# Another order for the opening of an eight-core cross-attention kernel

**Profile.** How to read it: one execution, slowest core, us unless ns; L and a number is a source line. 1 busy time by engine, 2 the same in 40 slices (tenths; PEclk the granted TensorE clock), 3 DMA queues, 4 the chain that set the end, 5 groups by cost and what they waited for, 6 DMA issues and landing times.

```text
span 212.6 us, 6963 instructions; the slowest of 8 cores (204.7 to 212.6 us)
## 1 busy us (share of the span) xinstructions
PE 188.4 (89%) x2776; PEld 158.1 (74%) x2776; DVE 146.6 (69%) x275; ACT 122.1 (57%) x403; POOL 59.8 (28%) x114
## 2 busy tenths in 40 slices
PE   7469999999499999999999999799979869998970
PEld 6458888967377888888888787578878758776660
DVE  1225576982679999958686699746845987897434
ACT  2226831122265979985734357698715747999810
POOL 2004093000002342322222030633220363557601
PEclk9757999999799999999999999999999966999997
DMA  5799098667966985398999364798485449865200
GB/s 157 168 258 179 14 336 318 192 195 187 358 196 201 240 191 117 106 260 235 312 313 303 117 200 125 211 283 248 114 211 133 103 104 211 205 167 134 59 28 25
DMA packets 65435, 39.94 MB, mean 188 GB/s; under 512 B 35436, under 2 KB 56188, under 8 KB 65404
## 3 DMA queue, kind: packets, MB, share of 16 engines
q1 hardware_dynamic: 65404, 39.51, 68.0%
HBM read 22.19 MB, written 17.30 MB: 186 GB/s over the span
## 4 chain that ended last, share of the span: by engine, by line
PE 63%; DVE 8%; issue 8%; DMA 7%; ACT 6%; POOL 3%; SPq 2%; POOLq 0%; DVEq 0%; ACTq 0%
PE psum L868 14%; PE psum L870 12%; PE psum L869 11%; PE psum L1009 6%; PE psum L1034 6%; PE psum L1022 5%; ACT prob L611 4%; DMA kT<-in_w_q 4%; PE psum L960 4%; PE psum L892 3%; DMA val_dram<-val_out 3%; POOL prob L526 2%; DVE prob L801 2%; DVE prob L796 2%; PE psum L953 1%
## 5 line engine op out<-in xcount | busy, mean ns | idle before, releaser
L611 ACT ACTIVATE prob<-prob,shift 128x128 f32<-128x128 f32 x128 | 49.6, 394 | 6.0 <-POOL shift L533 6.0
L743 DVE TENSOR_SCALAR qT<-psum,u1s 128x512 f32<-128x512 f32 x32 | 34.4, 1122 | 5.7 <-PE psum L870 5.4
L526 POOL TENSOR_TENSOR prob<-prob,weight 128x512 f32<-128x512 f32 x32 | 33.3, 1040 | 2.5
L583 ACT ACTIVATE kT<-psum 128x512 f32<-128x512 f32 x32 | 19.1, 597 | 25.2 <-PE psum L870 24.3
L796 DVE TENSOR_TENSOR prob<-psum,pos_in 128x512 f32<-128x512 f32 x32 | 22.0, 687 | 11.0 <-PE psum L1009 9.0
L521 POOL TENSOR_TENSOR weight<-inverse,mask_i 128x4 f32<-128x4 f32 x32 | 6.4, 199 | 71.1 <-DVE inverse L813 70.8
L726 DVE TENSOR_TENSOR pos_out<-psum,u2r 128x320 f32<-128x320 f32 (+3 forms) x32 | 18.8, 590 | 10.3 <-PE psum L870 5.5
L1009 PEld LDWEIGHTS psum<-kT,qT 64*64 64x64 f32 x1024 | 18.6, 139 | 9.5 <-issue 5.8
L1034 PE MATMUL psum<-probT,val_in 128*64 128x64 f32 x512 | 22.5, 232 | 3.5 <-issue 2.1
L611 ACT ACTIVATION_READ_ACCUMULATOR prob<-prob,shift 128x1 f32 x128 | 24.7, 193 | 0.0
L1009 PE MATMUL psum<-kT,qT 64*64 64x64 f32 x1024 | 23.1, 230 | 1.7 <-DVE prob L796 1.7
(11 more groups left out here) (93 smaller groups left out, 352.3 us busy)
## 6 DMA issues: line engine op xcount, KB each, us to landing
pos_dram<-pos_out SPq DMA_DIRECT2D x32, 256.0 KB, 3.1
val_dram<-val_out SPq DMA_DIRECT2D x32, 256.0 KB, 4.1
pos_in<-pos_dram SPq DMA_DIRECT2D x32, 256.0 KB, 5.0
val_in<-val_dram SPq DMA_DIRECT2D x32, 256.0 KB, 4.8
h_tok<-in_h SPq DMA_DIRECT2D x2, 512.0 KB, 6.9
mlp<-in_mlp_w SPq DMA_DIRECT2D x2, 512.0 KB, 14.2
x_tok<-in_x SPq DMA_DIRECT2D x2, 256.0 KB, 3.5
att<-in_w_r SPq DMA_DIRECT2D x1, 512.0 KB, 4.6
```

What stands on the lines that cost most here:

```text
L526: nc.gpsimd.tensor_tensor(p, p, weight[:, g % 4, :].unsqueeze(2).to_broadcast([128, GP, TOT]), ALU.mult).then_inc(prob_done, 1)
L611: last_exp = nc.scalar.activation(e, e, ACT.Exp, bias=shift[:, g % 4, p:p + 1], scale=EXP_SCALE, accum_out=total[:, g % 4, p:p + 1])
L743: last = nc.vector.tensor_scalar(query_cols(g, c), ps.rearrange("k (q s b) -> k q s b", q=2, s=XR), SHRINK, u1s[:, n + 1:n + 2], ALU.mult, ...
```

**Starting point.**

| what | value |
|---|---|
| profiled execution, its own time | 214.47 us |
| its span on the slowest core (core 5) | 212.6 us |
| spans of the eight cores | 204.7 to 212.6 us |
| TensorE matmul busy | 188.4 us (89%) |
| VectorE busy | 146.6 us (69%) |
| ScalarE busy | 122.1 us (57%) |
| GpSimd busy | 59.8 us (28%) |
| DMA moved | 39.94 MB, mean 188 GB/s |
| chain that ended last | PE 63%, DVE 8%, issue 8%, DMA 7%, ACT 6% |

**Reference program.**

```python
h = jnp.concatenate([mem, x], axis=1)          # x, mem: (128, 64, 128) f32
q = (x @ w_q).reshape(b, nh, seg_len, d)       # reshape, not transpose: nh=16, d=64
k = (h @ w_k).reshape(b, nh, total, d)
v = (h @ w_v).reshape(b, nh, total, d)
r = (R[-total:] @ w_r).reshape(1, nh, total, d)
ac = jnp.einsum('bhid,bhjd->bhij', q + u1, k)
bd = jnp.einsum('bhid,bhjd->bhij', q + u2, r)
bd = bd[:, :, i_idx, shift_idx]                # relative shift by row
s = jnp.where(causal, ac + bd, 0.0) / d ** 0.5
p = softmax(jnp.where(s == 0.0, -inf, s)) * att_mask[:, None, :, None]
y = (p @ v).reshape(b, seg_len, nh * d) @ mlp_w + x
return layernorm(y) * ln_gamma + ln_beta
```

**Modification.** The prologue has three more slots (8 to 21 in place of 11 to 21) and another order of jobs: folds first, then the 16 positions in pairs with the first eight queries between them, two values, and only then the keys. Half of the queries (odd ones) are evicted by ScalarE in place of VectorE. w_q is loaded third, ahead of w_r; w_v comes ahead of w_k. mlp_w (with beta and gamma behind it) leaves the opening and is loaded in four pieces of each half at slots 7 to 10 of the first head. The splits of w_q are done by halves of the columns and come first; w_k's high part moves from VectorE to ScalarE. Six values in place of eight stand ahead of slot 16, so ten in place of eight are done in slots 16 and 17.

```diff
-    SETUP = 11
+    SETUP = 8
+    MLP_SLOT, MLP_STEPS = FIRST + 1, 4
...
-    TOKEN_SLOT = SETUP + 3
+    TOKEN_SLOT = SETUP + 6
...
-        slots[SETUP + 1] += TOKENS[:2] + FOLD[:2] + first[:1] + FOLD[2:3] + first[1:2] + FOLD[3:] + first[2:at_start]
-        rest = first[at_start:]
-        for k, job in enumerate(POS):
-            slots[SETUP + 2].append(job)
-            if k % 4 == 3 and rest:
-                slots[SETUP + 2].append(rest.pop(0))
-        slots[SETUP + 3] += rest + values[:EARLY_VALUES]
-        slots[SETUP + 4] += values[EARLY_VALUES:MID_VALUES]
+        slots[SETUP + 1] += FOLD + q[:2]
+        slots[SETUP + 2] += pairs[0] + q[2:3] + pairs[1] + q[3:4] + TOKENS[:2]
+        slots[SETUP + 3] += pairs[2] + q[4:5] + pairs[3] + q[5:6] + pairs[4] + q[6:7]
+        slots[SETUP + 4] += pairs[5] + q[7:8] + pairs[6] + values[:1] + pairs[7] + values[1:2]
+        slots[SETUP + 5] += first[:4] + values[2:3]
+        slots[SETUP + 6] += first[4:] + values[3:4]
+        slots[SETUP + 7] += values[4:MID_VALUES]
...
             sp.dma_start(R_tok, R).then_inc(R_loaded, 16)
             sp.dma_start(x_tok[:, :], rows(x_rows, 0, XR * MODEL)).then_inc(x_loaded, 16)
+            sp.dma_start(wq_raw, w_q).then_inc(wq_loaded, 16)
             sp.dma_start(wr_raw, w_r).then_inc(wr_loaded, 16)
...
             sp.dma_start(h_tok[:, :], rows(h_rows, 0, HR * MODEL)).then_inc(h_loaded, 16)
-            sp.dma_start(wq_raw, w_q).then_inc(wq_loaded, 16)
+            sp.dma_start(wv_raw, w_v).then_inc(wv_loaded, 16)
             sp.dma_start(wk_raw, w_k).then_inc(wk_loaded, 16)
-            sp.dma_start(wv_raw, w_v).then_inc(wv_loaded, 16)
-            for z in range(2):
-                sp.dma_start(mlp[HALF * z:HALF * (z + 1), :, :], mlp_w.rearrange("(a d) m -> d a m", d=D)).then_inc(mlp_loaded, 16)
...
+            def load_late_weights(step):
+                a = slice(step * NB // MLP_STEPS, (step + 1) * NB // MLP_STEPS)
+                for z in range(2):
+                    sp.dma_start(mlp[HALF * z:HALF * (z + 1), a, :],
+                                 mlp_w.rearrange("(a d) m -> d a m", d=D)[:, a, :]).then_inc(mlp_loaded, 16)
...
+                    if n == 0 and 0 <= i - MLP_SLOT < MLP_STEPS:
+                        load_late_weights(i - MLP_SLOT)
...
+                    if kind == "query_act":
+                        g, c = what
+                        last = nc.scalar.activation(query_cols(g, c), ps.rearrange("k (q s b) -> k q s b", q=2, s=XR),
+                                                    ACT.Identity, bias=u1s[:, n + 1:n + 2], scale=SHRINK)
...
@@ TensorE, before the prologue's slots
+            pe.wait_ge(wq_loaded, 16)
+            for c in range(NC):
+                last = nc.tensor.transpose(psum[:, c // 4, 128 * (c % 4):128 * (c % 4 + 1)], wq_raw[:, 128 * c:128 * (c + 1)], ident[:, :])
+            last.then_inc(wqT_done, 1)
             pe.wait_ge(RT_copied, 1)
             pe.wait_ge(wr_loaded, 16)
             for b in range(NB):
                 last = nc.tensor.matmul(r_products[:, NR * b:NR * (b + 1)], wr_raw[:, D * b:D * (b + 1)], RT, start=True, stop=True)
             last.then_inc(r_done, 1)
-            pe.wait_ge(wq_loaded, 16)
-            for c in range(NC):
-                last = nc.tensor.transpose(psum[:, c // 4, 128 * (c % 4):128 * (c % 4 + 1)], wq_raw[:, 128 * c:128 * (c + 1)], ident[:, :])
-            last.then_inc(wqT_done, 1)
```

More of the change, by code:

```diff
@@ L53, in xattn_program @@
     LATE_VALUES = 8
-    EARLY_VALUES, MID_VALUES = 4, 8
+    MID_VALUES = 6
     def mixed(jobs, others, every):
@@ L69, in prologue_slots @@
         values = [("val_dve" if k % 2 else kind, what) for k, (kind, what) in enumerate(VAL)]
-        at_start = 4
-        first, second = sorted(KEYS[0]), KEYS[1]
+        first, second = sorted(KEYS[0])[:NC], KEYS[1]
+        q = [("query_act" if c % 2 else "query", (0, c)) for c in range(NC)]
+        pairs = [POS[2 * k:2 * k + 2] for k in range(8)]
         slots[SETUP] += TOKENS[2:]
-        slots[SETUP + 1] += TOKENS[:2] + FOLD[:2] + first[:1] + FOLD[2:3] + first[1:2] + FOLD[3:] + first[2:at_start]
-        rest = first[at_start:]
-        for k, job in enumerate(POS):
-            slots[SETUP + 2].append(job)
-            if k % 4 == 3 and rest:
-                slots[SETUP + 2].append(rest.pop(0))
-        slots[SETUP + 3] += rest + values[:EARLY_VALUES]
-        slots[SETUP + 4] += values[EARLY_VALUES:MID_VALUES]
+        slots[SETUP + 1] += FOLD + q[:2]
[5 more added lines that the diff above has]
+        slots[SETUP + 7] += values[4:MID_VALUES]
         spread(slots, values[MID_VALUES:], range(GROUPS, GROUPS + VALUE_LAG))
@@ L116, in xattn_program @@
     PROLOGUE, BODY, LAST = prologue_slots(), head_slots(False), head_slots(True)
-    ON_ACT = ("tokens", "fold", "val", "key")
+    ON_ACT = ("tokens", "fold", "val", "key", "query_act")
     ON_DVE = ("tokens", "fold", "pos", "val_dve", "query", "part", "set")
@@ L333, in in_key_order, with twice, repeated @@
             return tile.rearrange("m (c e d) -> m c e d", e=2, c=NC)
-        def twice(tile, k):
-            return tile.rearrange("m (a r d) -> m a r d", r=2, d=D)[:, :, k, :]
+        def twice(tile, part):
+            return tile.rearrange("m (a r d) -> m a r d", r=2, d=D)[:, NB // 2 * part:NB // 2 * (part + 1), :, :]
+        def repeated(tile, part):
+            blocks = tile.rearrange("m (a d) -> m a d", d=D)[:, NB // 2 * part:NB // 2 * (part + 1), :]
+            return blocks.unsqueeze(2).to_broadcast([128, NB // 2, 2, D])
         def by_half(tile):
@@ L397, in _ @@
             sp.dma_start(h_tok[:, :], rows(h_rows, 0, HR * MODEL)).then_inc(h_loaded, 16)
-            sp.dma_start(wq_raw, w_q).then_inc(wq_loaded, 16)
+            sp.dma_start(wv_raw, w_v).then_inc(wv_loaded, 16)
             sp.dma_start(wk_raw, w_k).then_inc(wk_loaded, 16)
-            sp.dma_start(wv_raw, w_v).then_inc(wv_loaded, 16)
-            for z in range(2):
-                sp.dma_start(mlp[HALF * z:HALF * (z + 1), :, :], mlp_w.rearrange("(a d) m -> d a m", d=D)).then_inc(mlp_loaded, 16)
-            sp.dma_start(beta_b[:, :], beta.partition_broadcast(128)).then_inc(beta_loaded, 16)
-            sp.dma_start(gamma_b[:, :], gamma.partition_broadcast(128)).then_inc(beta_loaded, 16)
+            def load_late_weights(step):
[3 more added lines that the diff above has]
+                                 mlp_w.rearrange("(a d) m -> d a m", d=D)[:, a, :]).then_inc(mlp_loaded, 16)
+                if step == MLP_STEPS - 1:
+                    sp.dma_start(beta_b[:, :], beta.partition_broadcast(128)).then_inc(beta_loaded, 16)
+                    sp.dma_start(gamma_b[:, :], gamma.partition_broadcast(128)).then_inc(beta_loaded, 16)
             def store_jobs(n, slots, jobs):
@@ L502, in _ @@
             nc.gpsimd.memset(minus_scale[:, :], -EXP_SCALE).then_inc(pool_fills, 1)
+            for part in range(2):
+                pool.wait_ge(wq_high, part + 1)
+                nc.gpsimd.tensor_tensor(twice(wq_lo[:, :], part), repeated(wq_raw, part), twice(wq_hi[:, :].bitcast(F32), part),
+                                        ALU.subtract).then_inc(wq_split, 1)
+            pool.wait_ge(wv_high, 1)
+            nc.gpsimd.tensor_tensor(wv_lo[:, :], wv_raw, wv_hi[:, :].bitcast(F32), ALU.subtract).then_inc(wv_split, 1)
             pool.wait_ge(wk_high, 1)
@@ L506, in _ @@
                                     ALU.subtract).then_inc(wk_split, 1)
[L507 to L512, removed]
             pool.wait_ge(small_copied, 1)
@@ L637, in _ @@
             block_program(-1, range(SETUP, SETUP + 1))
+            act.wait_ge(wq_loaded, 16)
+            for part in range(2):
+                nc.scalar.activation(twice(wq_hi[:, :], part), repeated(wq_raw, part), ACT.Copy).then_inc(wq_high, 1)
+            act.wait_ge(wqT_done, 1)
+            nc.scalar.activation(wqT[:, 0:4, :], psum[:, 0, :].rearrange("k (c m) -> k c m", c=4), ACT.Copy).then_inc(wqT_copied, 1)
             act.wait_ge(r_done, 1)
@@ L643, in _ @@
             last.then_inc(r_copied, 1)
-            act.wait_ge(wqT_done, 1)
-            nc.scalar.activation(wqT[:, 0:4, :], psum[:, 0, :].rearrange("k (c m) -> k c m", c=4), ACT.Copy).then_inc(wqT_copied, 1)
             act.wait_ge(small_done, 1)
@@ L655, in _ @@
             last.then_inc(small_copied, 1)
-            block_program(-1, range(SETUP + 1, SETUP + 2))
-            for k in range(2):
-                nc.scalar.activation(twice(wq_hi[:, :], k), wq_raw.rearrange("m (a d) -> m a d", d=D), ACT.Copy).then_inc(wq_high, 1)
+            act.wait_ge(small_copied, 1)
+            block_program(-1, range(SETUP + 1, SETUP + 3))
             act.wait_ge(wv_loaded, 16)
             nc.scalar.activation(wv_hi[:, :], wv_raw, ACT.Copy).then_inc(wv_high, 1)
-            block_program(-1, range(SETUP + 2, FIRST + GROUPS))
+            block_program(-1, range(SETUP + 3, SETUP + 4))
+            act.wait_ge(wk_loaded, 16)
```

(12 more changed lines are left out.)

**Outcome.** Run time went up by 6.0%.

The changed kernel takes 227.2 us (median; 226.18 to 228.05) against 215.59 us before: 1.0596 times as long, 95% interval 1.0441 to 1.075. It is slower, where 210.2 us was forecast. The profiled execution took 226.18 us, with a span of 224.4 us on its slowest core, core 4. A time is a median over a kernel's runs, while a ratio and its interval compare only runs in the faster of the chip's two states, so the two differ a little (one run of the changed kernel at 235.13 us, in the slower state, is in neither).

What follows compares the result with a forecast made beforehand. The prediction took TensorE to bound the kernel, busy for 188 of 212.6 us. It summed 215.4 - 5.2 (folds sooner) + 0.5 (VectorE's pace) - 0.5 (stall) = 210.2 us, 8 in 10 between 206.5 and 213.8.

Steps and rivals of the forecast that it cites:

- The pieces of mlp_w in the first head ... I count nothing: First head: late mlp_w pieces take transfer time where buffers are loaded two slots ahead; counted as 0 us.
- The forecast's own rival: Positions and first head: TensorE waits some 3 us at four-bank ring, late mlp_w delays loads 2 to 3; 216 us, no own chance.
- The start of the folds: Opening: with w_q loaded ahead of w_r, folds start near 11.4 us in place of 16.65; 5.2 us gained.
- All on the path: After the opening: the whole 5.2 us shortens the kernel, since the work behind is the same and TensorE-bound.
- The stall where the first scores wait for their positions: First scores: stall of 1.84 us on VectorE, then 2.67 on TensorE, moves earlier with little change; 0.5 us taken off.
- The 0.5 us given back for VectorE's pace with the positions: Positions and queries: per cycle VectorE needs 3.5 us against TensorE's 3.8, so close that 0.5 us is added.

Runs made afterwards that it cites:

- fillers: Changed kernel with mlp_w, beta and gamma loaded in the opening, plus 14 unused 128-column matmuls in TensorE's waits for w_q, w_r and r's copies: 217.66 us.

**Why the prediction was wrong.**

The main cause of the slowdown is the late load of mlp_w, beta and gamma. With these loads put back into the opening the changed kernel took 219.3 us in place of 227.2, and the kernel before took 224.8 us in place of 214.7 with this one part of the change alone.

- **"The pieces of mlp_w in the first head ... I count nothing": this is the step that failed most.** The reason given was that buffers are loaded two slots ahead. That protects loads, but the store of positions has a ring of four buffers that VectorE must wait for, and in that stretch of the first head the DMA engines of core 2 were at 0.95 to 1.02 of their time before the change. With the late load, VectorE waited 10.1 us in place of 1.6 for stores on core 2, and TensorE waited for VectorE. From the tenth to the fourteenth group of the first head (groups 9 to 13, counted from 0) the median core took 38.5 us in place of 29.7. TensorE idled there for 2.9 to 7.2 us on the eight cores (0.0 to 0.6 before), which is most of that loss; its mean granted clock fell from 1.00 to between 0.87 and 0.95, and the share of this was not isolated. The forecast's own rival named a hold-up of loads, at 2 to 3 us; VectorE waited for stores, and the late load cost 8 to 10.
- **How the cost divides.** With only beta and gamma (128 KB) back in the opening the kernel took 222.0 us, and groups 9 to 13 took 33.6 us, so the two, loaded into every partition, are a large part. The first half of mlp_w, issued before those groups, cost little: groups 2 to 9 took 29.1 us against 28.7. With the late loads issued from ScalarE's queue most of the loss stayed: groups 9 to 13 took 35.5 us, and the kernel 223.5. The Trainium skill, "DMA: Bandwidth & Descriptors", section "Issuing engines are not separate DMA queues", says that DMAs from any issuer run on the same 16 engines and that a second issuer saves issue time alone. This trace agrees as to the engines, which stood at 0.96 of their time on core 2 while TensorE idled. Whether the 3.0 us less in that stretch come from issue time, from order in the queue or from the other moment of the loads stays open.
- **The start of the folds (the products of w_q with r, which open the main work), 5.2 us sooner: it was 2.9 us by the median of the cores, 17.0 to 14.1.** The load of w_q, taken to land at 6.3 us, landed at 6.0 to 8.2, and that of w_r, taken at 8.6, at 8.0 to 9.8. On the three cores that had w_q by 6.5 us the products of w_r and R (the r products) ran in 2.0 us, as forecast, and the folds began at 11.3 to 11.7 us, against 11.4 forecast. On the other five these products took 3.6 us, and the folds began at 14.0 to 14.6. On core 4 the granted clock was 0.50 from 10 to 18 us, the lower level of 1.2 GHz, after waits for w_q and w_r. With unused matmuls in these waits all cores took 2.0 us. The Trainium skill, "TensorE: Matmul & The Clock Gate", Part 1, says that the clock follows how busy the engine has lately been; the trace with fillers agrees. The forecast took the 2.01 us of one core; in that same trace of the kernel before, three of the eight cores had already taken 3.6 us. The folds, counted as unchanged work, were slower too: 6.3 us on core 4, and 3.7 with the unused matmuls on core 0.
- **"All on the path": most of it was not.** Scores began 2.5 us sooner, of which by an estimate 1.4 are two values put off to later slots (TensorE takes 0.70 us for each in the trace before). The first addition, which needs positions back from DRAM, came only 0.7 us sooner: their load stood in the queue behind a value's store and the second head's tokens. With that load put first, and mlp_w early, it came 5.4 us sooner than with mlp_w early alone, and the kernel took 216.2 us in place of 219.3, with intervals that overlap.
- **The stall where the first scores wait for their positions, of which 0.5 us was to go: it grew.** VectorE waited 3.8 to 5.8 us for the first positions on the eight cores, in place of 1.3 to 2.9, and the first addition of scores and the third lay 14.4 us apart in place of 11.5. The trace of core 4 also shows ScalarE waiting 4.6 us for a value buffer, with ten values behind slot 16 on six buffers; that the ten values are the reason was argued, not isolated.
- **The 0.5 us given back for VectorE's pace with the positions: the size met by luck.** From the first position to the first scores TensorE idled for 0.47 us on every core, but in a wait for ScalarE's copy of tokens. It did not wait for VectorE there. (ScalarE took the odd queries ahead of the first scores alone, four of the kernel's 32.)

Still open is the last 0.7% (216.2 against 214.7 us) with mlp_w early and the load of positions first. In that trace the first addition comes 5.1 us sooner than before the change, and 3.9 us of this are gone again two groups later, where ScalarE and VectorE wait for value buffers.

**What to carry to other kernels.**

Before moving a transfer to a "quiet" stage, read the DMA share of that very stretch beside the compute engines' busy time, and ask what waits for stores as well as for loads: here a load whose second half fell where the DMA engines of one core stood at 0.95 to 1.02 cost 8 to 10 us, while in the opening it put off the first addition of scores by 1.0 us at most (53.0 us with it early and 52.0 with it late; 52.7 and 52.6 in the old order). What is won at the head of a chain counts only at the next thing that the chain waits for; here that was a load in a queue, and its place in the queue was worth some 3 us by the medians. A duration is read on all cores before it goes into a sum: the r products took 2.0 us on one core and 3.6 on another before anything was changed.

**What the runs showed of the hardware.**

- Two loads of 64 KB that give every partition the same 512 bytes took 5.7 and 8.5 us to land on core 4 in the busy stretch, where the two pieces of mlp_w of 128 KB issued just ahead of them took 5.4 and 6.6. The second landed 1.5 to 6.7 us behind the last piece on the eight cores, while the last two pieces landed 0.5 to 2.2 us apart. With the two moved to the opening the kernel took 222.0 us in place of 227.2.
- The same r products (32 small matmuls) took 2.0 us on some cores and 3.6 on others within one execution of one program, behind the same loads; unused matmuls of 128 columns in the waits made them 2.0 us on all eight.
- On core 2 of the changed kernel the records show a clock of 1.00 from 8 to 14 us, though the r products took 3.60 us there as on the cores shown at 0.50: the duration of a known group is the surer sign.
